# A graph layer with attention and experts: the sorting one-hots of 20 chunks built in three instructions

## The diff under test

The sorting one-hots of a unit are written by three instructions over all 20 chunks instead of 40 over one chunk each: two comparisons and one multiplication, with chunks interleaved by two and places, columns and values in bf16. Only `by_place` carries the edge's value, sign, exponent and mantissa, put together in `list_values`. `iota_c` is doubled for the interleaving. The products of a perm unit read both sides with a step of two elements. The low part of the first K weights is made ahead of the first one-hots, and the two quarters of each later half follow in two turns, after the one-hots. On GpSimd the long `iota_n` comes after the constants, with a semaphore of its own, and the warm-up of TensorE is 13 products on `iota_c` instead of 10 on `iota_n`. The addresses of the tiles change with their sizes.

```diff
@@ -82,7 +82,7 @@
 
 
     RING = 4
-    WARM = 10
+    WARM = 13
     units = [("xt", 0)]
     for i in range(NT):
         units += [("v", 0, i)] + ([("xt", i + 1)] if i + 1 < NT else [])
@@ -532,13 +532,9 @@
 
         @block.gpsimd
         def _(pool):
-            nc.gpsimd.iota(iota_n[:, :, :].rearrange("p (k s) c -> p k s c", s=2), [[1, TH // 2], [SIGN, 2], [0, IL]], base=CODE,
-                           channel_multiplier=0, allow_small_or_imprecise_dtypes=True)
-            nc.gpsimd.iota(iota_c[:, :], [[1, LC]], base=0, channel_multiplier=0, allow_small_or_imprecise_dtypes=True)
-            nc.gpsimd.iota(iota_b[:, :], [[1, BINS]], base=0, channel_multiplier=0, allow_small_or_imprecise_dtypes=True)
-            nc.gpsimd.drain().then_inc(iota_b_set, 1)
             nc.gpsimd.memset(ident[:, :], 0.0)
             nc.gpsimd.memset(tri[:, :], 1.0)
+            nc.gpsimd.iota(iota_b[:, :], [[1, BINS]], base=0, channel_multiplier=0, allow_small_or_imprecise_dtypes=True)
             nc.gpsimd.drain()
             nc.gpsimd.affine_select(out=ident[:, :], in_=ident[:, :], compare_op=ALU.not_equal, fill=1.0, base=0,
                                     pattern=[[-1, 128]], channel_multiplier=1)
@@ -549,8 +545,11 @@
             nc.gpsimd.memset(ones_b[:, :], 1.0)
             nc.gpsimd.memset(pre[:, :, 0:1], 0.0)
             nc.gpsimd.iota(iota_g[:, :], [[1, CU]], base=0, channel_multiplier=0, allow_small_or_imprecise_dtypes=True)
+            nc.gpsimd.iota(iota_c[:, :, :], [[1, LC], [0, IL]], base=0, channel_multiplier=0, allow_small_or_imprecise_dtypes=True)
             nc.gpsimd.drain().then_inc(consts_set, 1)
-
+            nc.gpsimd.iota(iota_n[:, :, :].rearrange("p (k s) c -> p k s c", s=2), [[1, TH // 2], [SIGN, 2], [0, IL]], base=CODE,
+                           channel_multiplier=0, allow_small_or_imprecise_dtypes=True)
+            nc.gpsimd.drain().then_inc(iota_n_set, 1)
             nc.gpsimd.memset(ones[:, :], 1.0)
             nc.gpsimd.memset(rw_raw[:, :, :], 0.0)
             nc.gpsimd.iota(tok_id[:, :], [[T, NT]], base=0, channel_multiplier=1)
@@ -728,8 +727,8 @@
                     nc.scalar.drain().then_inc(free[slot(("k", m))], 1)
                 if m >= KLAG:
                     keys_back(m - KLAG)
-                if m % HK == 0 and m < KF:
-                    split_hi(J_K + m // HK + 1)
+                if m % HK < 2 and m < KF:
+                    split_hi(J_K + m // HK + 1, quarters=(m % HK,))
 
 
             def attention_hi(n):
@@ -991,22 +990,26 @@
 
             def bin_one_hots():
 
-                dve.wait_ge(iota_b_set, 1)
+                dve.wait_ge(consts_set, 1)
                 V_.tensor_tensor(bin_oh[:, :, :], bin_f[:, :].unsqueeze(1).to_broadcast(by_bin),
                                  iota_b[:, :].unsqueeze(2).to_broadcast(by_bin), ALU.is_equal)
                 V_.drain()
 
             def list_values():
 
-                V_.tensor_scalar(src_a[:, :], src_l[:, :], 1.0 / 128, 1.0, ALU.mult, ALU.add)
                 V_.scalar_tensor_tensor(dst_l[:, :], dst_h[:, :], -float(TH), dst_i[:, :], ALU.mult, ALU.add)
+                V_.tensor_scalar(src_high[:, :], src_l[:, :], 16, None, ALU.logical_shift_left)
                 V_.drain()
                 V_.tensor_scalar(dst_l[:, :], dst_l[:, :], 2.0 * CODE, None, ALU.add)
                 V_.drain()
                 V_.tensor_scalar(dst_sign[:, :], dst_l[:, :], 1, 31, ALU.bitwise_and, ALU.logical_shift_left)
                 V_.tensor_scalar(dst_exp[:, :], dst_l[:, :], 1, 23, ALU.logical_shift_right, ALU.logical_shift_left)
                 V_.drain()
-                V_.tensor_tensor(as_i(dst_b), dst_sign[:, :], dst_exp[:, :], ALU.bitwise_or)
+                V_.tensor_tensor(dst_sign[:, :], dst_sign[:, :], dst_exp[:, :], ALU.bitwise_or)
+                V_.drain()
+                V_.tensor_tensor(as_i(edge_f), dst_sign[:, :], src_high[:, :], ALU.bitwise_or)
+                V_.drain()
+                V_.tensor_copy(edge_v[:, :], edge_f[:, :])
                 V_.drain()
 
             flat = lambda t: t[:, :, :].rearrange("p b c -> p (b c)")
@@ -1075,15 +1078,16 @@
 
             def place_one_hots(u):
 
-                b = u % 2
+                b, of = u % 2, slice(u * PC, (u + 1) * PC)
+                pairs = lambda t, n: t.rearrange("p (q n) c -> p q n c", n=n)
+                each = lambda t, n: t[:, of].rearrange("p (q c) -> p q c", c=IL).unsqueeze(2).to_broadcast([128, PC // IL, n, IL])
+                every = lambda n: iota_c[:, 0:n, :].unsqueeze(1).to_broadcast([128, PC // IL, n, IL])
                 if u >= 2:
                     wait_unit(("perm", u - 2))
-                for n, c in enumerate(chunks_of(u)):
-                    rows = 128 if c < EVENC else EDGES
-                    V_.tensor_scalar(by_place[b][0:rows, n, :], iota_c[0:rows, 0:128], slot_p[0:rows, c:c + 1],
-                                     src_a[0:rows, c:c + 1], ALU.is_equal, ALU.mult)
-                    V_.tensor_scalar(by_column[b][0:rows, n, :], iota_c[0:rows, :], slot_c[0:rows, c:c + 1],
-                                     dst_b[0:rows, c:c + 1], ALU.is_equal, ALU.mult)
+                V_.tensor_tensor(pairs(by_place[b][:, :, :], 128), every(128), each(slot_p, 128), ALU.is_equal)
+                V_.tensor_tensor(pairs(by_column[b][:, :, :], LC), every(LC), each(slot_c, LC), ALU.is_equal)
+                V_.drain()
+                V_.tensor_tensor(pairs(by_place[b][:, :, :], 128), pairs(by_place[b][:, :, :], 128), each(edge_v, 128), ALU.mult)
                 V_.drain().then_inc(perm_oh_ready, 1)
 
             def add_places(u):
@@ -1140,8 +1144,8 @@
             firsts()
             places()
             groups()
+            split_lo(J_K)
             place_one_hots(0)
-            split_lo(J_K)
             place_one_hots(1)
 
 
@@ -1155,11 +1159,11 @@
                     dve.wait_ge(k_expd, m - 1)
                 V_.tensor_scalar(k_nm[:, b:b + 1], k_m2[:, b, 0:1], k_m2[:, b, 1:2], -1.0,
                                  ALU.max, ALU.mult).then_inc(k_max, 1)
-                if m % HK == 0:
-                    split_lo(J_K + m // HK + 1)
                 add_places(m)
                 if m + 2 < PU:
                     place_one_hots(m + 2)
+                if m % HK < 2:
+                    split_lo(J_K + m // HK + 1, quarters=(m % HK,))
 
             dve.wait_ge(k_expd, KF)
             dve.wait_ge(pads_set, 1)
@@ -1588,7 +1593,8 @@
                 of = chunks_of(u)
                 for n, c in enumerate(of):
                     rows = 128 if c < EVENC else EDGES
-                    last = mat(PB(key)[:, 0:LC], by_place[u % 2][0:rows, n, :], by_column[u % 2][0:rows, n, :],
+                    last = mat(PB(key)[:, 0:LC], by_place[u % 2][0:rows, n // IL * 128:(n // IL + 1) * 128, n % IL],
+                               by_column[u % 2][0:rows, n // IL * LC:(n // IL + 1) * LC, n % IL],
                                start=n == 0, stop=n == len(of) - 1)
                 last.then_inc(ready[slot(key)], 1)
 
@@ -1607,7 +1613,8 @@
 
             pe.wait_ge(consts_set, 1)
             for n in range(WARM):
-                mat(ps[RING - 1][:, 1, :], ones16[:, :], iota_n[:, 0:512 // IL, :].rearrange("p n c -> p (n c)"), start=True, stop=True)
+                mat(ps[RING - 1][:, 1, 0:LC * IL], iota_c[:, 0:128 // IL, :].rearrange("p n c -> p (n c)"),
+                    iota_c[:, :, :].rearrange("p n c -> p (n c)"), start=True, stop=True)
             normal_first(0)
             for i in range(NT):
                 values(0, i)
```

More of the change, by code:

```diff
@@ L294, in gps_layer @@
         dst_exp = following("dst_exp", [128, NP], i32, 4)
+        src_high = following("src_high", [128, NP], i32, 4)
+        edge_f = following("edge_f", [128, NP], f32, 4)
         assert off[0] <= TAIL + 2 * TP * 4
         off = [RC + RGS]
[L298 to L301, removed]
+        slot_p = following("slot_p", [128, NP], b16, 2)
+        slot_c = following("slot_c", [128, NP], b16, 2)
+        edge_v = following("edge_v", [128, NP], b16, 2)
         iota_n = following("iota_n", [128, TH, IL], f16, 2)
-        iota_c = following("iota_c", [128, LC], b16, 2)
+        iota_c = following("iota_c", [128, LC, IL], b16, 2)
+        src_f = following("src_f", [128, LC], f32, 4)
+        dst16 = following("dst16", [128, LC], f16, 2)
         assert off[0] <= RC + RCS
[L306 to L310, removed]
+        list_s = at("list_s", RC + RGS, [128, LC], i32)
+        assert LC * 4 <= 3 * NP * 2
         off = [RC + CS]
@@ L320, in gps_layer @@
         assert LIST >= TAIL + 2 * TP * 4 + KF * 512 + HK * TP * 4
[L322 to L325, removed]
+        PA, PB_ = PC * 128 * 2, PC * LC * 2
+        by_place = [at(f"by_place{b}", RC + b * (PA + PB_), [128, PC // IL * 128, IL], b16) for b in range(2)]
+        by_column = [at("by_column0", RC + PA, [128, PC // IL * LC, IL], b16),
```

(7 more changed lines are left out.)

## The computation

```python
xn = layernorm(x)
x = x + gnn(xn, src, dst) + mix(xn)         # gnn: two layers over the edges
x = x + ffn(layernorm(x))                   # 8 experts, top 2, and a shared one

def sage_layer(h, ...):                     # twice
    agg = segment_sum(h[edge_src], edge_dst)
    return h @ W_self + (agg * deg_inv[:, None]) @ W_neigh + b

def mix(x):                                 # linear attention, 16 heads of 64
    q = softmax(x @ Wq, axis=-1) * DH ** -0.5
    k = softmax(x @ Wk, axis=-2)            # over the tokens
    context = einsum('bhnd,bhne->bhde', k, v)
    return einsum('bhnd,bhde->bhne', q, context) @ Wo + bo
```

## Baseline

| | |
|---|---|
| time, median of 3 | 1183.87 us |
| the profiled execution, its own time | 1186.1 us |
| its span | 1184.3 us |
| TensorE busy over the span | 1140.4 us (96%) |
| VectorE busy over the span | 632.9 us (53%) |
| 60 to 90 us: TensorE / VectorE busy, granted clock | 27.05 / 29.24 us, 0.94 |
| 110 to 120 us, the same | 8.77 / 9.50 us, 0.66 |
| 120 to 130 us, the same | 8.16 / 9.67 us, 1.00 |
| 150 to 160 us, the same | 5.10 / 9.88 us, 0.83 |
| 170 to 180 us, the same | 10.00 / 6.67 us, 0.93 |
| first warm-up product of TensorE, after the constants | 8.73 us, then 4.45 us for ten |

### Its profile

The page is one execution under the profiler, slowest core; times in us unless marked ns, Lnnn a source line. Parts: engine busy times, 40 slices in busy tenths (PEclk is TensorE's granted clock), DMA queues, the critical chain, the costliest instruction groups (busy, mean ns, idle before and its releaser), DMA issues.

```text
span 1184.3 us, 17317 instructions
## 1 busy us (share of the span) xinstructions
PE 1140.4 (96%) x6768; PEld 991.2 (84%) x6768; DVE 632.9 (53%) x1027; ACT 459.7 (39%) x670; POOL 69.9 (6%) x88
## 2 busy tenths in 40 slices
PE   6998869999999999999999999999999999999998
PEld 4778768877777899988888999888989989989886
DVE  5798884576666563221255342434545546446445
ACT  4412122257788512120232422214555555545540
POOL 3000000000000000000000061110000000000003
PEclk9998989999999999999999999999999999999999
DMA  6212020123211222360201432366666675675647
GB/s 234 72 72 72 1 72 18 55 100 115 93 63 40 72 72 71 106 211 1 71 1 61 169 73 104 115 245 219 233 239 205 232 254 189 233 266 181 240 167 269
DMA packets 76488, 157.02 MB, mean 133 GB/s; under 512 B 7160, under 2 KB 7432, under 8 KB 76432
## 3 DMA queue, kind: packets, MB, share of 16 engines
q1 hardware_dynamic: 64908, 127.30, 31.1%
q10 hardware_dynamic: 7300, 15.41, 3.6%
q0 software_dynamic: 4224, 13.55, 3.6%
HBM read 135.69 MB, written 20.54 MB: 132 GB/s over the span
## 4 chain that ended last, share of the span: by engine, by line
PE 83%; DVE 10%; ACT 2%; DVEq 1%; POOL 1%; issue 1%; DMA 1%; POOLq 0%; ACTq 0%
PE ps L1506 25%; PE ps L1508 25%; PE ps L1507 25%; DVE by_column L1085 3%; DVE by_place L1083 3%; PE ps L1604 2%; DVE w_lo L934 1%; PE ps L1545 1%; DMA y_second<-expert_rows,slots 1%; ACT w_hi L651 1%; PE ps L1628 1%; POOL iota_n L535 0%; DVEq L1097 0%; POOL y_second L631 0%; PE ps L1663 0%
## 5 line engine op out<-in xcount | busy, mean ns | idle before, releaser
L934 DVE TENSOR_TENSOR w_lo<-w_raw,w_hi 128x2048 fp32r<-128x2048 f32 x108 | 243.4, 2288 | 150.1 <-ACT w_hi L651 149.3
L651 ACT CAST w_hi<-w_raw 128x2048 fp32r<-128x2048 f32 x108 | 202.7, 1912 | 87.3 <-PE ps L1508 66.0
L1508 PE MATMUL ps<-xe_hi,w_lo 128*128 128x224 f32 x512 | 140.5, 274 | 0.0
L1507 PE MATMUL ps<-xe_lo,w_hi 128*128 128x224 f32 x512 | 140.4, 274 | 0.0
L1506 PE MATMUL ps<-xe_hi,w_hi 128*128 128x224 f32 x512 | 140.4, 274 | 0.0
L1506 PE MATMUL ps<-w_hi,he_hi 128*128 128x512 f32 (+1 forms) x256 | 101.2, 395 | 0.0
L1508 PE MATMUL ps<-w_hi,he_lo 128*128 128x512 f32 (+1 forms) x256 | 100.1, 391 | 0.0
L1507 PE MATMUL ps<-w_lo,he_hi 128*128 128x512 f32 (+1 forms) x256 | 100.0, 391 | 0.0
L1506 PE MATMUL ps<-w_hi,xt_hi 128*128 128x512 f32 (+1 forms) x240 | 96.0, 400 | 3.9 <-DVE xt_lo L1109 1.4
L1506 PEld LDWEIGHTS ps<-xe_hi,w_hi 128*128 128x128 f32 x512 | 98.3, 192 | 0.5
L1507 PEld LDWEIGHTS ps<-xe_lo,w_hi 128*128 128x128 f32 x512 | 98.3, 192 | 0.4
(11 more groups left out here) (292 smaller groups left out, 2186.6 us busy)
## 6 DMA issues: line engine op xcount, KB each, us to landing
w_raw<-in_L_ffn_w SPq DMA_DIRECT2D x64, 1024.0 KB
w_raw<-in_L_gnn_W_neigh SPq DMA_DIRECT2D x8, 1024.0 KB
w_raw<-in_L_gnn_W_self SPq DMA_DIRECT2D x8, 1024.0 KB
w_raw<-in_L_ffn_shared_gate_up SPq DMA_DIRECT2D x8, 1024.0 KB
w_raw<-in_L_mix_Wv SPq DMA_DIRECT2D x4, 1024.0 KB
w_raw<-in_L_mix_Wk SPq DMA_DIRECT2D x4, 1024.0 KB
w_raw<-in_L_mix_Wq SPq DMA_DIRECT2D x4, 1024.0 KB
w_raw<-in_L_mix_Wo SPq DMA_DIRECT2D x4, 1024.0 KB
```

Source lines behind the costliest of these rows:

```text
L651: copy(w_hi[b][:, s * HK:(s + 1) * HK, :], w_raw[s][:, :, :]).then_inc(hi_done, 1)
L934: V_.tensor_tensor(w_lo[b][:, k, :], w_raw[s][:, :, :], as32(w_hi[b][:, k, :]), ALU.subtract).then_inc(lo_done, 1)
L1507: mat(out_ap, lh, rl, start=False, stop=False)
L1508: return mat(out_ap, ll, rh, start=False, stop=stop)
```

## Measured

The edit saved 2.4% of the run time.

| kernel | median us | ratio to before, 95% interval |
|---|---|---|
| before | 1183.69 (1182.42 to 1185.44) | |
| changed | 1155.57 (1153.46 to 1156.03) | 0.9758 [0.9745, 0.9771] |

The change saves 28.1 us, 2.4%. The profiled executions have spans of 1184.3 and 1153.6 us, 30.7 us apart; that of before took 1186.1 us, 2.4 us over its median, so an account from the two traces comes out about that much too large.

The account below looks back on a forecast made before the run. The prediction took VectorE, not TensorE, to bind the kernel from about 67 to 180 us. Terms of -20 (waits), -2 (clock) and -1.5 (start), about -23 to -24 us, gave 1160.5 us, 8 in 10 between 1152 and 1168.

Parts of the forecast that it names:

- VectorE binds the stretch from 67 to 180 us, and TensorE's 21.7 us of waits go but for some 2: K tiles: maxima queue behind 40 one-hot instructions on VectorE; with three instructions TensorE's waits go, about 20 us saved.
- A unit's one-hots take 5.2 to 5.9 us, at the rate of the older broadcast form interleaved by two: VectorE, K tiles: 9040 elements at 0.65 ns take 5.9 us at most, 5.2 if some 0.16 us of each instruction is fixed.
- The clock gives 2 us: TensorE's granted clock, 0.66 and 0.83 in two windows, should hold better, saving 2 us.
- The start gives 1 to 2 us: Kernel start: shorter constants let TensorE's warm-up begin perhaps 3 us sooner, of which 1 to 2 us were counted.
- The quarters of weights remove the two long stalls around 96 and 150 us: K tiles: placing quarters of weights behind the sorting one-hots removes two long stalls; no separate size given.
- The rival: three instructions at the rate of float32: VectorE, K tiles: 9040 elements cost 10.3 us against 9.48, kernel about 1190 us; a slower kernel was given 0.05.
- Strided weight loads could take back a few us: TensorE's sorting products: loading weights with a stride could cost a few us more.
- The sum: Whole kernel: -20 for waits, -2 for clock, -1.5 for start, about -23 to -24 us.

## Looking back

### Why the prediction held, and where its sum was off

The main cause: VectorE set the pace of the K tiles by building the sorting one-hots, 9.5 us a unit in 40 small instructions, and with 5.2 us in three large ones it no longer does. Put into the old kernel alone, the new one-hots gave 1159.85 us, 24.8 us under the 1184.68 us that the kernel before took beside it, where the whole change gives 28.1. Taking away the pairing of chunks alone, so that the same three instructions took 9.9 us a unit, gave 1180.20 us.

- *VectorE binds the stretch from 67 to 180 us, and TensorE's 21.7 us of waits go but for some 2.* Right. Of the waits named, 17.6 us on drains and 3.0 of the 4.1 us at "issue" are gone, 20.6 in all; a turn takes 9.26 us, in the 9 to 10 forecast, and TensorE never waits inside the K tiles. The other 1.2 us at "issue" lie at 44 us, outside the stretch, and should not have been counted in it; the two waits of 0.9 and 0.8 us at the end of the stage are there before and after.
- *A unit's one-hots take 5.2 to 5.9 us, at the rate of the older broadcast form interleaved by two.* Right: 0.516 ns an element, 5.2 us a unit. The Trainium skill, "VectorE: DVE Perf Modes", section "What auto-detection actually checks", says that an operation of two tensors gets two elements a cycle if every tensor is of 16 bits and has a step of one. The runs agree: with a step of zero in the innermost place the same instruction took 1.035 ns an element.
- *The clock gives 2 us.* This term was mis-sized: in TensorE's time it is 7.6 us. The prediction read averages over 10 us (0.66 and 0.83); cut at the gaps, five stretches of the kernel before lie at 0.50 to 0.80, behind gaps of 2.95 to 5.93 us of TensorE; 0.50 is the lower level, 1.2 GHz, all through. At 111 us, behind 3.5 us of idle time, the 20 sorting products took 3.42 us; at full clock they take 1.9. The 7.6 us are read from one trace, and no run changed the clock alone.
- *The start gives 1 to 2 us.* A little small: 2.7 us in the traces. With the long iota and the ten products on it first again, and all else new, the kernel took 1158.06 us, 2.5 more.
- *The quarters of weights remove the two long stalls around 96 and 150 us.* This step was wrong as a cause, though the stalls are gone: the shorter one-hots remove them by themselves. With order and halves as before and all else new the kernel took 1155.65 us, against the changed one's 1155.57; its trace is 1.0 us longer in the K tiles. The stall on ScalarE's split is still there, 4.67 us of VectorE, but the one-hots are made two units ahead and VectorE has slack. With the 40 instructions put back and the order, the quarters and the new start kept, the kernel took 1173.88 us: there the three bring 10.8 us. The parts do not add up, 24.8 alone and 10.8 alone against 28.1 together. The wait of 2.95 us ahead of K tile 0, for one, goes with either of them.
- *The rival: three instructions at the rate of float32 take 10.3 us a unit, and the kernel 1190 us.* The mechanism is real. With each value broadcast by a step of zero the three took 9.9 us a unit and the kernel 1180.20 us. Its price over the 40 instructions, 0.8 us in each of eight units or 6.6 us in all, came close to the 6.3 us over the 1173.88 us with the 40 put back, in part by luck: a tile took 0.5 us longer, and the one with the last unit, which needs only 34 small instructions, 1.9 us. What it left out is that the order, the quarters and the start bring 10.8 us when the one-hots are slow.
- *Strided weight loads could take back a few us.* They did not: 20 sorting products took 1.93 us with a step of two and 1.88 us on plain rows, some 0.4 us over all eight units.
- *The sum.* -23 was forecast, -28.1 measured; the clock is most of the difference. The traces say -30.7, 2.4 of which lie in the profiled execution of before being that much over its median. The time itself came out inside the range, but with one term at a quarter of its size and a cause that was not one.

### What to carry to other kernels

Where an engine's queue holds many small instructions ahead of a result that others wait for, price the queue by rows of the form that is to replace it, and price with it the TensorE clock that is lost behind the long gaps: here 7.6 of the stage's 25.3 us. Broadcast a 16-bit value for VectorE over pairs of neighbours, so that no operand has a step of zero in its innermost place; without that, the three instructions were slower than the 40. Before a reordering is credited with the end of a stall, ask if the engine has slack once its work is short; here it had, and the order was worth some 1 us.

### What the runs showed of the hardware

- The old form, a comparison and a multiplication with two values per partition, took 0.22 us from start to start for 128 elements and 0.24 us for 196: 0.26 ns an element and some 0.19 us for each instruction. It is the faster one by the element and lost by this fixed cost, 40 times a unit. The form with two tensors costs some 0.08 us beside its elements; cut into 30 instructions a unit it took 7.1 us, where the 40 took 9.5. The Trainium skill, "VectorE: DVE Perf Modes", section "The perf-mode tier table (the rule you actually need)", has the first form at up to four elements a cycle and the second at two at most with 16-bit data; the slopes of 0.26 and 0.516 ns, a quarter and a half of the 1.035 ns with a step of zero, agree.
- On GpSimd the iota of 196 columns took 0.29 us, that of 392 elements with each column twice 2.26 us, and that of 628 elements 5.07 to 5.74 us. Twice the elements, in another form, took nearly eight times as long; which part of the form costs this no run shows.
- In the changed kernel the earlier warm-up left TensorE idle but for 1.1 us of transposes from 9.2 to 13.35 us, and the first V products then ran from 13.94 to 16.07 us at 0.43 us each instead of 0.23, with a granted clock of 0.86 between 13 and 25 us. The start still came out 2.7 us ahead: the first V product started at 13.35 us, in the kernel before at 16.07.
